# Attention 0: the three-part split of the row maxima by operations of two tensors, and one group of weighted values a slot sooner on TensorE

**Trace summary.** One profiled execution on the slowest core, in us unless ns is written; L12 is line 12 of the kernel. 1 busy time (PEld: TensorE's weight loads), 2 busy tenths in 40 slices (PEclk: granted clock), 3 DMA queues, 4 the chain that ended last, 5 costly groups with the idle time before them and its releaser, 6 DMA issues. The chain is left out here.

```text
span 897.1 us, 17153 instructions
## 1 busy us (share of the span) xinstructions
PE 753.0 (84%) x5738; PEld 510.2 (57%) x5738; DVE 633.3 (71%) x1423; ACT 540.4 (60%) x1195; POOL 389.8 (43%) x484
## 2 busy tenths in 40 slices
PE   4368989889889879578999999759999866999996
PEld 3223323333333322477889999637777655878884
DVE  3076876887886772668777776247888866888985
ACT  0215655665666555466888888448888644555553
POOL 3543543344432300105221000079999653777674
PEclk9999976997997795789999999979999887999999
DMA  5465533443343200300000000000000070365430
GB/s 137 59 82 79 80 56 53 61 68 57 62 65 58 37 4 1 114 21 1 1 1 2 1 2 1 1 2 2 2 1 2 1 192 3 108 169 134 118 106 24
DMA packets 81178, 44.19 MB, mean 49 GB/s; under 512 B 7121, under 2 KB 79298, under 8 KB 80962
## 3 DMA queue, kind: packets, MB, share of 16 engines
q1 hardware_dynamic: 81090, 43.07, 23.8%
HBM read 27.83 MB, written 2.25 MB: 34 GB/s over the span
## 5 line engine op out<-in xcount | busy, mean ns | idle before, releaser
L597 DVE TENSOR_REDUCE att_negmax<-att_p_max 128x2 f32<-128x512 f32 x256 | 172.0, 689 | 75.2 <-PE att_p_max L481 71.5
L682 ACT ACTIVATE att_probs<-att_p_sT 128x1024 f32<-128x1024 f32 x128 | 130.9, 1025 | 80.8 <-PE att_p_sT L487 80.1
L481 PE MATMUL att_p_max<-att0p_QK 48*128 48x256 bf16 x512 | 112.3, 315 | 45.6 <-DVE att_negmax L597 30.6
L2057 POOL TENSOR_TENSOR moe_z_lo<-moe_z,moe_z_hi 128x512 fp32r<-128x512 f32 x64 | 96.8, 1523 | 55.2 <-ACT moe_z_hi L2010 54.4
L487 PE MATMUL att_p_sT<-att0p_QK 51*128 51x256 bf16 x512 | 111.2, 313 | 0.0
L481 PEld LDWEIGHTS att_p_max<-att0p_QK 48*128 48x128 bf16 x512 | 29.8, 98 | 134.9 <-DVE att_negmax L597 76.5
L509 PE MATMUL att_p_o<-att_probs,att0p_V 128*32 128x256 f32 x1024 | 100.2, 471 | 0.2 <-ACT att_probs L682 0.2
L948 POOL TENSOR_TENSOR ffn0s_rstd<-ffn0s_var_eps,top_minus_half 128x2 f32<-128x2 f32 x16 | 11.7, 734 | 193.8 <-DVE ffn0s_var_eps L935 193.8
L902 PE MATMUL ffn0s_p_h<-ffn0s_u_hi,top_ffn_all 128*128 128x256 f32 x256 | 69.5, 305 | 17.3 <-DVE ffn0s_u_lo L1163 16.9
L1163 DVE TENSOR_TENSOR ffn0s_g_lo<-ffn0s_g,ffn0s_g_hi 128x512 fp32r<-128x512 f32 x64 | 49.6, 790 | 42.4 <-ACT ffn0s_g_hi L1107 41.0
L2048 DVE TENSOR_TENSOR moe_z<-moe_act_u,top_ffn_all 128x512 f32<-128x512 f32 x64 | 73.7, 1152 | 2.2
(11 more groups left out here) (250 smaller groups left out, 2004.3 us busy)
## 6 DMA issues: line engine op xcount, KB each, us to landing
top_ffn_all<-combine SPq DMA_DIRECT2D x32, 512.0 KB, 6.8
att0p_QK<-att_parts SPq DMA_DIRECT2D x192, 64.0 KB
top_X<-in_L_attn_x SPq DMA_DIRECT2D x4, 512.0 KB, 6.9
att_raw<-in_L_ffn_h_w SPq DMA_DIRECT2D x8, 256.0 KB, 3.9
out_x<-top_X SPq DMA_DIRECT2D x8, 256.0 KB, 2.3
top_wo_all<-gates SPq DMA_DIRECT2D x4, 256.0 KB
top_gbo_all<-gates SPq DMA_DIRECT2D x4, 256.0 KB
top_wo_all<-gates SPq DMA_DIRECT2D x1, 1024.0 KB, 6.2
```

Source lines behind the costliest of these rows:

```text
L481: mm = pe.matmul(bank(at)[:, i, :], QK[r][rows, g, 0, i * P:(i + 1) * P], QK[r][rows, g, 1, :], start=True, stop=True)
L597: dve.tensor_reduce(negmax[:, :, w, g], bank(at)[:], AX.X, ALU.max, negate=True).then_inc(drained, 1)
L682: act.activation(probs[g % 2][:, t % 2], p_sT[t % 2][:], ACT.Exp).then_inc(exped, 1)
L2057: pool.tensor_tensor(z_lo[e % RING][:], z[e % RING][:], z_hi[e % RING][:].bitcast(F32), ALU.subtract).then_inc(z_lo_ready, 1)
```

**Starting point.**

| what | value |
| --- | --- |
| median of three runs | 894.76 us |
| the profiled execution: its own time, and its span in the trace | 898.87 us, 897.1 us |
| mean granted TensorE clock over the span | 0.914 of full speed |
| busy: TensorE, VectorE, ScalarE, GpSimd | 753.0, 633.3, 540.4, 389.8 us |
| reductions of `p_max` (L597, VectorE) | 256, 172.0 us busy, 689 ns each |
| idle time of TensorE before score tiles L481 | 45.6 us, 30.6 of it ended by L597 |
| score tiles L481 and L487 (TensorE) | 512 matmuls each, 112.3 and 111.2 us busy |
| probabilities times values L509 (TensorE) | 1,024 matmuls, 100.2 us busy |

**Reference program.**

```python
SCALE = DIM_HEAD ** (-0.5)                      # DIM 128, HEADS 16, DIM_HEAD 8
h = _layernorm(x, axis=-1) * (1 + ca) + sa      # x: (16, 256, 128)
q = (x @ Wq + bq).reshape(B, S, H, Dh)          # x here is that h
latent = x @ Wl + bl
k = (latent @ Wk + bk).reshape(B, S, H, Dh)
v = (latent @ Wv + bv).reshape(B, S, H, Dh)
scores = jnp.einsum('bihd,bjhd->bhij', q, k) * SCALE
attn = jax.nn.softmax(scores, axis=-1)
out = jnp.einsum('bhij,bjhd->bihd', attn, v).reshape(B, S, D)
out = out @ Wo + bo
```

**Patch.** The two conversions `tensor_copy` of the split become `tensor_tensor` with the same tensor as both operands and the operation max. The split is cut in two: the first two operations stay before the reduction of slot 0, the last two now come before that of slot 1. On TensorE the groups (1, 0) and (1, 1) of probabilities times values move from slots 2 and 3 to slots 1 and 2; the other groups stay.

```diff
--- before.py
+++ after.py
@@ -42,9 +42,9 @@
 SROWS = MAXROW + 3
 
 PES = {"back": 1, "max_turn": 3, "out": 5, "ln": 6, "q": 9, "k": 10, "v": 13, "O": 14,
-       "pv_s": {14: (0, 0), 15: (0, 1)}, "pv_t": {2: (1, 0), 3: (1, 1), 6: (2, 0), 7: (2, 1), 10: (3, 0), 11: (3, 1)}}
+       "pv_s": {14: (0, 0), 15: (0, 1)}, "pv_t": {1: (1, 0), 2: (1, 1), 6: (2, 0), 7: (2, 1), 10: (3, 0), 11: (3, 1)}}
 SCORES = 8
-DVE = {"negmax": 0, "out": 5, "stats": 6, "O": 14}
+DVE = {"negmax": 0, "negrest": 1, "out": 5, "stats": 6, "O": 14}
 ACTS = {"OTn": 1, "maxT": 1, "hT": 6, "qk": 10, "parts": 10, "OT": 10, "v": 12}
 GATES = 4
 
@@ -596,17 +596,19 @@
             dve.wait_ge(filled, at + 1)
             dve.tensor_reduce(negmax[:, :, w, g], bank(at)[:], AX.X, ALU.max, negate=True).then_inc(drained, 1)
 
-        def neg_chain(eng, b):
-
-            eng.wait_ge(drained, RING["max", b, TILES - 1] + 1)
-            at_least(eng, max_turned, b)
-            eng.tensor_copy(negparts[:, :, :, 0, :], negmax[:]).then_inc(neg_step, 1)
-            eng.wait_ge(neg_step, 3 * b + 1)
-            eng.tensor_tensor(negrest[:], negmax[:], negparts[:, :, :, 0, :], ALU.subtract).then_inc(neg_step, 1)
-            eng.wait_ge(neg_step, 3 * b + 2)
-            eng.tensor_copy(negparts[:, :, :, 1, :], negrest[:]).then_inc(neg_step, 1)
-            eng.wait_ge(neg_step, 3 * b + 3)
-            eng.tensor_tensor(negparts[:, :, :, 2, :], negrest[:], negparts[:, :, :, 1, :], ALU.subtract
+        def dve_neg_first(dve, b):
+
+            dve.wait_ge(drained, RING["max", b, TILES - 1] + 1)
+            at_least(dve, max_turned, b)
+            dve.tensor_tensor(negparts[:, :, :, 0, :], negmax[:], negmax[:], ALU.max).then_inc(neg_step, 1)
+            dve.wait_ge(neg_step, 3 * b + 1)
+            dve.tensor_tensor(negrest[:], negmax[:], negparts[:, :, :, 0, :], ALU.subtract).then_inc(neg_step, 1)
+
+        def dve_neg_rest(dve, b):
+            dve.wait_ge(neg_step, 3 * b + 2)
+            dve.tensor_tensor(negparts[:, :, :, 1, :], negrest[:], negrest[:], ALU.max).then_inc(neg_step, 1)
+            dve.wait_ge(neg_step, 3 * b + 3)
+            dve.tensor_tensor(negparts[:, :, :, 2, :], negrest[:], negparts[:, :, :, 1, :], ALU.subtract
                               ).then_inc(neg_ready, 1)
 
         def dve_normalise_O(dve, b):
@@ -633,7 +635,9 @@
             f, m, s, t, y = n, n - 2, n - 3, n - 4, n - 5
             for slot in range(TILES):
                 if slot == DVE["negmax"] and batch_valid(s):
-                    neg_chain(dve, s)
+                    dve_neg_first(dve, s)
+                if slot == DVE["negrest"] and batch_valid(s):
+                    dve_neg_rest(dve, s)
                 if slot == DVE["out"] and batch_valid(y):
                     dve_add(dve, y)
                 if slot == DVE["O"] and batch_valid(t):
```

**After the run.** Run time went down by 3.9%.

| | median of its runs | lowest to highest | profiled execution, its span |
| --- | --- | --- | --- |
| before, with later runs of it | 895.26 us, 4 runs | 894.66 to 901.6 us | 898.87 us, 897.1 us |
| after | 860.45 us, 4 runs | 857.48 to 866.77 us | 857.48 us, 855.7 us |

The ratio of after to before is 0.9605 with a 95% interval from 0.9536 to 0.9674: 34.8 us less by the medians. The profiled execution of after is the fastest of its four, that of before 3.6 us slower than the median of before.

A forecast was written before the change was run, and what follows sets the result against it. TensorE's wait for VectorE's whole split, and the low clock behind it, were taken to bound each step; 15 steps at 2.8 us give about 42 us, with some us counted against that: 853 us, between 840 and 872.

The forecast's parts named there:

- What bounds the kernel: Head of a step: TensorE waits 1.83 us before slot 2 because VectorE makes the whole split before reducing slot 0.
- The operations of two tensors as a shorter split: VectorE's split: four operations of 0.19 us, some 0.8 us instead of 1.9; slot 0 reduced some 1.5 us sooner.
- The sum: Slot 4 about 2.6 to 3.1 us after slot 1; 15 steps times 2.8 us, about 42 us gained.
- The group of values moved into slot 1 fills the rest of the wait: TensorE, slot 1: the moved group, 0.64 us at full clock, fills what is left of the wait; slot 3 loses a group.
- The clock as part of the price: Behind the wait the granted clock is 0.52 until about 192.3 us, so slot 4 starts 5.63 us after slot 1.
- The size: Whole kernel: 853 us, between 840 and 872; faster by over 0.2% with a chance of 0.93.
- some us: Counted against the gain: VectorE gets nearly full and the rows of the maxima must land by slot 8, now sooner.
- The way to the other side: Exponentials unfinished in slot 1, maxima's DMA late in slot 8, clock falls longer: about 900 us; slower by over 0.2%, 0.03.

**Why the prediction was right, and which step of it was wrong.**

**What bounds the kernel: right.** TensorE stood still at the head of a step because VectorE made the whole split of the maxima before it reduced the bank that TensorE needed next, and in the step that was read its clock fell to the lower level (0.52 granted, 1.2 GHz) behind the 1.83 us of waiting. The main cause of the measured 34.8 us is that this wait went: with the reduction of slot 0 put between the two halves of the split, and nothing else changed, the kernel took 864.36 us beside 896.1 us of before. The wait there was 0.57 us, and the granted clock over the steps from 108 to 245 us 0.99 instead of 0.84.

**The operations of two tensors as a shorter split: wrong, and the one step that failed.** The prediction took 0.19 us for each, from the one operation of two tensors that stands between the two conversions, and so a split of 0.8 instead of 1.9 us. With the operations alone the kernel took 893.06 us, ratio 0.9955 (0.9908 to 1.0003), and the second one took 1.14 us, as long as the conversion (1.13 us). In the changed kernel they still take 392 and 540 ns at the median. With the conversions put back into the changed kernel it took 859.0 us, no more than with the operations (860.45 us).

What lengthens them is GpSimd. The timeline of the kernel before has the two side by side:

```profile
186.03 0.60 POOL L812 CAST top_ffn_all<-att_raw 128x512 fp32r<-128x512 f32 x1
...
186.29 0.38 DVE L603 CAST att_negparts<-att_negmax 128x32 bf16<-128x32 f32 x1
...
186.71 0.19 DVE L605 TENSOR_TENSOR att_negrest<-att_negmax,att_negparts 128x32 f32<-128x32 f32 x1
186.72 1.31 POOL L814 TENSOR_TENSOR top_ffn_all<-att_raw,top_ffn_all 128x512 fp32r<-128x512 f32 x1
186.93 1.13 DVE L607 CAST att_negparts<-att_negrest 128x32 bf16<-128x32 f32 x1
```

GpSimd's subtraction for the later weights runs until 188.03 us, and the second conversion until 188.06 us. The operation of 0.19 us from which the prediction took its price began at 186.71 us, just as GpSimd was between two instructions (186.63 and 186.72 us); that it was short for this reason, and not for its form, fits the rows but was not tested by itself. When GpSimd was made to wait until the split was done, the same conversion took 0.18 us and the kernel 861.2 us beside 899.91 us, with the split whole and no other edit (ratio 0.9596, 0.9533 to 0.9659). The Trainium skill, page "SBUF — State Buffer", section "SBUF: two separate sides", says that VectorE and GpSimd share one pair of ports as an exclusive lock for a whole instruction, taken by VectorE's operations with two inputs in SBUF too. The trace agrees: both forms waited, to within 0.03 to 0.06 us of the end of GpSimd's instruction, while a reduction from PSUM took its 0.69 us beside a running instruction of GpSimd.

The sum survived this error because of the other half of the change, the cut: after it most of the wait for GpSimd stands behind the reduction of slot 0, and that reduction runs beside GpSimd's instruction. It starts 0.65 us after the head of the split instead of 1.91, so 1.26 us sooner where 1.5 was forecast, and slot 4 came 2.85 us after slot 1, as forecast (2.6 to 3.1 us). The prediction had not foreseen that the cut would do this without shorter operations; so far the number is luck.

**The group of values moved into slot 1 fills the rest of the wait: right in place, worth little.** The two groups moved a slot sooner alone brought nothing (896.22 us, ratio 0.9997): the waits of TensorE shrank by 10 us in the stage, but some of up to 1.7 us stayed and the clock was low as before (0.81). On top of the cut split they may bring a few us; the runs don't settle it.

**The clock as part of the price: right, and now shown.** With five unused matmuls in the wait and the split left whole, the granted clock over the steps from 108 to 245 us rose from 0.84 to 1.00, and the kernel took 881.01 us beside 899.91 us. A step took 18.13 us in the mean before, 16.85 us with the fill (from 59.7 to 312.5 us in 15 steps), and about 15.05 us in the steps in which GpSimd was held back. So of the 3.1 us that a step lost, at least 1.3 us was the clock; the rest is the wait and about 0.5 us by which the fill was too long.

The kernel before shows the same in its own steps (stretch, length, busy time of the five engines, granted clock, DMA share, GB/s):

```profile
131.85:155.04 23.19, 21.17 (x154) 7.29 (x150) 14.60 (x29) 11.51 (x17) 9.38 (x11) 0.63 0.39 54
155.04:170.09 15.05, 14.03 (x154) 5.66 (x150) 13.10 (x28) 11.29 (x17) 6.12 (x8) 1.00 0.43 62
170.09:186.29 16.20, 14.04 (x154) 5.66 (x150) 14.25 (x28) 11.30 (x17) 7.77 (x10) 1.00 0.47 69
186.29:203.90 17.61, 15.45 (x154) 5.80 (x150) 14.34 (x28) 11.32 (x17) 7.76 (x10) 0.90 0.39 62
```

The second waited 0.68 us before slot 2, the others 1.83 us. The wait cost 1.15 us where the clock stayed up behind it (16.20 against 15.05 us); the clock cost nothing in that step, 1.4 us in the fourth, which the prediction had read, and 7 us in the first. That one step stood so near the mean of 18.13 us was luck too.

**The size: near.** The sum was 15 steps at 2.8 us, 42 us; between the first and the last split the profiled executions show 40.2 us. The medians of all runs differ by 34.8 us, since the profiled execution of after was 3.0 us faster than its median and that of before 3.6 us slower. The 853 us foretold are 894.76 less the whole 42 us: the "some us" counted against the gain, for a VectorE nearly full and the rows of the maxima due sooner, are not in it. 860.45 us was measured, within 840 to 872 us.

**The way to the other side did not come about:** from 108 to 245 us no wait of TensorE for the maxima's DMA in slot 8 or for the exponentials in slot 1 shows, and the clock there is 1.00. The one wait for that DMA, in the first batch, is there in both kernels (4.89 us before, 3.94 us after).

**What to carry to other kernels.**

When a tiny operation has a long median and a short minimum, look at what ends just before it ends on the other engines, before its form is changed: here one wait on GpSimd was worth as much as the whole change. Where an engine must do a chain of small things and also free a buffer that TensorE waits for, free the buffer in the middle of the chain. A wait of TensorE is to be priced with the clock behind it, and a fill that leaves part of the wait standing may bring nothing. That clock is read over many steps: one step may show none of its cost or several times the mean.

**What the runs showed of the hardware that was not expected.**

- An operation of two tensors on VectorE whose both operands are the same tensor in SBUF waited for GpSimd's running instruction just as a conversion of one tensor did (1.14 and 1.13 us; the shortest of the first 0.19 us, and the conversion 0.18 us with GpSimd held back).
- With waits of 0.43 to 0.69 us before slot 2 in each step from 112 to 245 us the granted clock stayed at 1.00 there (the cut split alone, and GpSimd held back). Waits of 1.83 us were followed by a low clock for about 3 us (at 188.94 us, 0.52) to about 17 us (at 134.50 us), but two of them, at 172.75 and 244.25 us, by none; waits of 1.27 us, with the groups moved alone, by none to about 20 us. The Trainium skill, page "TensorE: Matmul & The Clock Gate", section "HAM oscillation — how this bites in real kernels", tells of kernels in which every turn of a loop waits and so starts at the low clock again. The trace agrees in part: 0.84 over the steps with the wait and 1.00 with the wait filled by unused matmuls, but not every step with the wait had a low clock behind it.
